# Numbering rows in a scratch tensor by partition first, and reading them back in four transfers in place of eight

## What was changed

Result rows get the number `k*T*P + p*T + t` (partition first) in place of `k*T*P + t*P + p`. So one partition's rows of consecutive tiles lie side by side, and a read-back of four tiles takes runs of 4 KB where one of two tiles took runs of 1 KB. The read-back is four transfers of 512 KB in place of eight of 256 KB, with a semaphore each. The additions and the stores stay as they are, in number and in order; only the semaphore that an addition waits for changes.

```diff
+    PICKED_TOGETHER = 4
@@
-        picked_in = [[sem(f"picked_in{t}_{k}") for k in range(K)] for t in range(0, T, 2)]
+        picked_in = [[sem(f"picked_in{t}_{k}") for k in range(K)] for t in range(0, T, PICKED_TOGETHER)]
@@ SyncE, after the last scatter has landed
-            for t in range(0, T, 2):
+            for g in range(0, T, PICKED_TOGETHER):
                 for k in range(K):
-                    sp.dma_start(picked[:, k, t:t + 2, :],
-                                 results_dram[(k * T + t) * P:(k * T + t + 2) * P, :].rearrange("(t p) d -> p t d", p=P)
-                                 ).then_inc(picked_in[t // 2][k], 16)
+                    sp.dma_start(picked[:, k, g:g + PICKED_TOGETHER, :],
+                                 results_dram[k * T * P:(k + 1) * T * P, :].rearrange(
+                                     "(p t) d -> p t d", p=P)[:, g:g + PICKED_TOGETHER, :]
+                                 ).then_inc(picked_in[g // PICKED_TOGETHER][k], 16)
             for t in range(0, T, 2):
                 sp.wait_ge(picked_added, K * (t + 2))
                 sp.dma_start(out[t:t + 2].rearrange("t p d -> p t d"), acc[:, t:t + 2, :]).then_inc(out_done, 16)
@@ GpSimd
-            pool.iota(rows_dest, pattern=[[P, K * T]], base=0, channel_multiplier=1).then_inc(rows_made, 1)
+            pool.iota(rows_dest, pattern=[[T * P, K], [1, T]], base=0, channel_multiplier=T).then_inc(rows_made, 1)
@@ VectorE
             for a in range(0, T, 2):
                 for k in range(K):
-                    dve.wait_ge(picked_in[a // 2][k], 16)
+                    dve.wait_ge(picked_in[a // PICKED_TOGETHER][k], 16)
```

## The program it belongs to

```
x = x + attention(layernorm(x), ctx, mask)
h = layernorm(x)
aff = sigmoid(h @ wa);  p, i = top_k(aff, 2);  p = p / sum(p)
routed = sum over the 2 chosen experts e of p * (gelu(h @ rg[e] + rgb[e]) * (h @ rw1[e] + rb1[e]) @ rw2[e] + rb2[e])
out = x + shared_experts(h) + routed
```

## Baseline

| what | value |
|---|---|
| timed executions | 139.19, 140.85, 140.5 us |
| span of the profiled execution | 140.0 us (its own device time is not listed beside it) |
| busy PE, DVE, ACT, POOL | 110.6, 71.6, 50.2, 69.8 us |
| DMA packets, bytes | 32600, 27.00 MB |
| chain that ended last, share of the span | DMA 38%, POOL 16%, issue 15%, PE 11% |
| read-back issues | 8 of 256 KB, median 5.4 us to landing |

### Profiler output for the unedited kernel

The page is one execution under the profiler, slowest core; times in us unless marked ns, Lnnn a source line. Parts: engine busy times, 40 slices in busy tenths (PEclk is TensorE's granted clock), DMA queues, the critical chain, the costliest instruction groups (busy, mean ns, idle before and its releaser), DMA issues.

```text
span 140.0 us, 2628 instructions
## 1 busy us (share of the span) xinstructions
PE 110.6 (79%) x573; PEld 87.7 (63%) x574; DVE 71.6 (51%) x250; ACT 50.2 (36%) x153; POOL 69.8 (50%) x124
## 2 busy tenths in 40 slices
PE   6999898898999999708997999997899999600000
PEld 6778677884444888606886888885788887300000
DVE  0794698678910225200457366666366666300492
ACT  3358735876030300002336255554245554200000
POOL 3448204792377777201024667647766777780000
PEclk9999999999999999555599999999999999975555
DMA  4999999999999989873123344434444520003995
GB/s 125 304 300 335 291 328 258 294 303 304 313 309 333 343 206 350 252 199 105 38 60 117 97 121 134 126 97 135 137 148 125 151 72 0 3 0 93 275 339 192
DMA packets 32600, 27.00 MB, mean 193 GB/s; under 512 B 2833, under 2 KB 31565, under 8 KB 32590
## 3 DMA queue, kind: packets, MB, share of 16 engines
q1 hardware_dynamic: 30334, 22.67, 57.3%
q0 software_dynamic: 2256, 4.22, 8.7%
HBM read 17.52 MB, written 11.32 MB: 206 GB/s over the span
## 4 chain that ended last, share of the span: by engine, by line
DMA 38%; POOL 16%; issue 15%; PE 11%; DVE 9%; SPq 3%; ACT 2%; POOLq 2%; DVEq 0%
DMA results_dram<-r_out,dest 26%; POOL slots_dram L407 10%; DMA xm_t<-results_dram 4%; PE bank L712 4%; DMA xs<-in_x_dram 3%; DVE stats L884 3%; DMA slots_dram<-rows,slot 3%; SPq L344 2%; POOL rstd L371 2%; DMA slots_in<-slots_dram 2%; POOL results_dram L428 2%; PE bank L699 2%; PE bank L477 1%; POOL dest L419 1%; POOLq L73 1%
## 5 line engine op out<-in xcount | busy, mean ns | idle before, releaser
L428 POOL DMA_INDIRECT results_dram<-r_out,dest x31 | 30.7, 990 | 22.6 <-issue 10.4
L712 PE MATMUL bank<-w_gu,slots_t 128*128 x124 | 34.4, 403 | 2.6 <-ACT slots_t L838 2.4
L1114 DVE TENSOR_TENSOR biased<-bank,bias_gu 128x256 f32<-128x256 f32 x31 | 13.1, 424 | 25.8 <-PE bank L712 25.8
L712 PEld LDWEIGHTS bank<-w_gu,slots_t 128*128 128x128 f32 x124 | 22.5, 202 | 5.7 <-issue 3.8
L845 ACT ACTIVATE r_gated<-biased 128x128 f32<-128x128 f32 x31 | 9.6, 309 | 30.4 <-DVE biased L1114 30.4
L407 POOL DMA_INDIRECT slots_dram<-rows,slot x16 | 15.6, 975 | 9.0 <-issue 4.6
L723 PE MATMUL bank<-w_d,r_yt 128*128 x62 | 18.6, 382 | 0.9 <-DVE r_yt L1134 0.9
L838 ACT COPY slots_t<-bank 128x256 f32<-128x256 f32 x31 | 11.6, 374 | 17.4 <-PE bank L699 17.3
L699 PE MATMUL bank<-ident,slots_in 128*128 128x128 f32 x62 | 12.7, 293 | 4.7 <-DMA slots_in<-slots_dram 4.7
L1125 DVE SCALAR_TENSOR_TENSOR r_y<-r_gated,slots_in,biased 128x128 f32<-128x128 f32 x31 | 10.9, 352 | 5.3 <-ACT r_gated L845 1.8
L723 PEld LDWEIGHTS bank<-w_d,r_yt 128*128 128x128 f32 x62 | 11.6, 190 | 2.9 <-issue 1.4
(11 more groups left out here) (109 smaller groups left out, 170.0 us busy)
## 6 DMA issues: line engine op xcount, KB each, us to landing
slots_dram<-empty SPq DMA_DIRECT2D x1, 3999.0 KB, 17.6
slots_in<-slots_dram SPq DMA_DIRECT2D x31, 129.0 KB, 2.1
w_gu<-in_L_ffn_rg_dram SPq DMA_DIRECT2D x8, 256.0 KB, 5.3
w_gu<-in_L_ffn_rw_dram SPq DMA_DIRECT2D x8, 256.0 KB, 6.0
w_d<-in_L_ffn_rw_dram SPq DMA_DIRECT2D x4, 512.0 KB, 5.7
xm_t<-results_dram SPq DMA_DIRECT2D x8, 256.0 KB, 5.4
bias_gu<-in_L_ffn_rgb_dram SPq DMA_DIRECT2D x2, 512.0 KB, 6.4
bias_gu<-in_L_ffn_rb_dram SPq DMA_DIRECT2D x2, 512.0 KB, 6.6
```

What stands on the lines that cost most here:

```text
L428: pool.indirect_dma_start(out=results_dram[:, :], out_offset=bass.IndirectOffsetOnAxis(ap=dest[:, c % RING:c % RING + 1], axis=0), in_=r_o ...
L712: mm = pe.matmul(bank[2 + c % 2][:, 0:2 * F], slots_t[:, c % 2, k, :], w_gu[:, k, bass.ds(e, 1), :], start=(k == 0), stop=(k == KC - 1))
L1114: dve.tensor_tensor(biased[:, c % 2, :], bank[2 + c % 2][:, 0:2 * F], bias_gu[:, bass.ds(e, 1), :].rearrange("p o f -> p (o f)"), ALU.add) ...
```

## Measured

Run time went up by 1.4%.

The kernel after takes 142.33 us (median of 8 runs), the kernel before 140.42 us (median of 8): a ratio of 1.014, with a 95% interval of 1.0102 to 1.0178. That is slower by about 2 us, less than 2%, and the interval excludes a ratio of 1.

What follows compares the result with a forecast made beforehand. It took the DMA engines to bound the last 13 us, VectorE close behind; coarser grain against hidden issues and possibly faster runs moved the end by -0.4 to +0.9 us, giving 140.4 us, between 138.4 and 142.1.

Steps and rivals of the forecast that it cites:

- the landing of the first MB: In the read-back: the first pair of tiles complete, and the first store issued, only after 1 MB, near 132.2 us.
- The fourteen additions behind it: On VectorE after the first MB: fourteen additions of 0.35 us, ending near 137.1 us if reads keep ahead.
- the rate: DMA in the read-back: the same 2 MB at 353 to 373 GB/s take 5.6 to 5.9 us, plus stores between.
- longer runs: In the read-back: runs of 4 KB may raise the rate; a tenth more lands the last read about 0.6 us earlier.
- grain: In the tail: first additions wait for 512 KB, not 256, starting about 0.7 us later; end moves -0.4 to +0.9 us.
- issues and scatters: Four read-back issues of about half a microsecond removed, giving next to nothing; scatters keep size and number, expected unchanged.
- strongest way to slower: Scatters to rows 8 KB apart land 0.1 us later in each of 31 tiles: about 144.0 us; slower by over 2%: 0.07.

## Afterwards

### Why the prediction was wrong

The forecast was no change, 140.4 us in a range of 138.4 to 142.1; measured were 142.33 us, a ratio of 1.014 (1.0102 to 1.0178). The step that failed is the landing of the first MB, the first two of the four reads: forecast about 5.0 us after the first read-back issue, measured 6.49 and 6.80 us. The fourteen additions behind it, 4.9 us forecast and 4.89 measured, then ended after 11.38 and 11.69 us, where the forecast had 9.9 to 11.2. All times below count from the first read-back issue, in us:

| kernel | long run of additions starts | last addition ends | tail ends |
|---|---|---|---|
| before, two profiles | 6.06, 5.73 | 10.25, 10.17 | 12.78, 12.75 |
| four transfers, old numbering | 5.68 | 10.48 | 13.0 |
| eight transfers, new numbering | 6.46 | 10.77 | 13.3 |
| after, two profiles | 6.49, 6.80 | 11.38, 11.69 | 13.9, 14.25 |
| after, 4 KB pieces in SBUF too | 6.32 | 11.10 | 13.7 |
| after, rows 9 KB apart | 5.18 | 9.98 | 12.56 |

With four transfers the long run waits for the first MB and has fourteen additions, with eight it waits for the third read, 768 KB, and has twelve.

**The main cause.** With partition-first numbers, rows that one transfer reads for neighbouring partitions lie 8 KB apart in the scratch tensor in place of 1 KB, and the reads slow down early in the read-back. This dip is 204 to 215 GB/s for two microseconds in both profiles of the kernel after, against 380 and 322 in the same two microseconds with the old numbering and the same four transfers. The first MB is complete 0.8 to 1.1 us later. The four coarse transfers put fourteen of the sixteen additions behind that point, and VectorE does them without a pause in 4.89 us, so the delay goes straight to the end. One unused row per partition, which makes the distance 9 KB, removed this dip (381 to 388 GB/s) and gave a tail of 12.56 us. The old numbering with four transfers and the distance of 9 KB were profiled once each.

**What failed: the rate.** The prediction let 2 MB pass at 353 to 373 GB/s in either numbering, with perhaps a tenth more, and so had the first MB complete after about 5 us. That rate was measured on other addresses; the new ones were taken as neutral. It also came from the two fastest microseconds of the tail before (129 to 130 and 135 to 136 us); between them the same profile moved only 236 to 330 GB/s, from 131.38 us on with stores among the reads (busy us of PE, PEld, DVE, ACT, POOL, then PEclk, DMA share, GB/s):

```profile
131.00:132.00 1.00, 0.00 (x0) 0.00 (x0) 0.36 (x2) 0.00 (x0) 0.00 (x0) 0.50 0.83 236
134.00:135.00 1.00, 0.00 (x0) 0.00 (x0) 1.00 (x5) 0.00 (x0) 0.00 (x0) 0.50 0.99 330
```

About 0.7 us of the miss is there with the old numbering too, where four transfers completed the first MB after 5.68 us.

**What failed: longer runs.** A gain of perhaps a tenth from runs of 4 KB was allowed for. Packets stayed under 2 KB, since the rows are apart on the SBUF side. With both sides contiguous the packets of the tail fell from 3296 to 1762, and after the dip the reads then moved 401 to 428 GB/s in slices of 0.45 us, against 382 to 391 in the kernel after; but the dip stayed (229 and 225 GB/s) and the tail took 13.7 us.

**What held: grain.** That the first pair of tiles is complete only after 1 MB, and that about fourteen additions of 0.35 us then run on, is what the trace shows (4.89 / 14 = 0.35 us). Priced alone, with the old numbering, it moved the last addition by 0.2 to 0.3 us and the end of the tail by 0.25 us, within the forecast of -0.4 to +0.9. The whole change moved the tail by 1.1 to 1.5 us.

**What held: issues and scatters.** Four issues less shortened the row of issues from 3.97 to 2.03 us, which the end doesn't show. The prediction's strongest way to slower had scatters to rows 8 KB apart land 0.1 us later in each of 31 tiles, for about 144.0 us; the loop over the slot tiles shows nothing of it. From the first read of a slot tile to the first read-back issue it took 67.3 and 65.2 us in two profiles before, 64.9 and 64.5 in two after. The distance slowed the reads, not the scatters.

**What stays open.** The tail accounts for 1.1 to 1.5 of the 1.9 us between the medians; the rest was not located, and with 2 us of spread ahead of the tail between profiles of one kernel it can't be. Why reads of rows 8 KB apart are slower was not measured, only that at 9 KB, with four transfers, they are not. Nor is 8 KB the only thing that brings a dip: the kernel before, with rows 1 KB apart and eight transfers, fell to 210 GB/s for a microsecond before its first store was issued. The kernel before against itself gave a ratio of 1.0108 (1.0027 to 1.0188). So the whole-kernel ratio with rows 9 KB apart, 1.0071 (1.0006 to 1.0136), shows neither a recovery nor a loss, and a second set of times of the kernel after, 1.0127 (0.995 to 1.0303), can't confirm the 1.014, which rests on one set of eight executions of each kernel. The slowdown and the recovery are shown in the tail. The Trainium skill, in "DMA: Bandwidth & Descriptors", section "Latency and other measured facts", reports copies that slow down as the row pitch in HBM grows through large powers of two (207 GB/s at 512 KiB, 103 at 4 MiB, 214 being full) and advises to pad the pitch by a few KiB; it calls its explanation by channels an inference. The traces here agree that padding helps, 204 to 215 GB/s at 8 KB and 381 to 388 with 1 KB of padding; a loss at so small a pitch the page does not list, and whether the cause is the same was not tested.

### What to carry to other kernels

A new layout of a scratch tensor is a new pattern of addresses: don't carry a transfer rate over from the old one, least of all from its fastest microseconds, and where partitions' rows come to lie 8 KB apart, as here, try a row of padding. Longer runs make larger packets only if both sides of the transfer have them; look at the packets. And before making transfers coarser, ask how much work of the next engine then waits behind the first data that is complete: here fourteen additions of 4.89 us, and a delay of 0.8 to 1.1 us ahead of them went to the end.

### What the runs showed of the hardware

- Reads of 1 KB pieces with partitions 8 KB apart, in four transfers, fell to 204 to 215 GB/s for about two microseconds, then recovered to 385 with the same transfers under way and no store yet; at 9 KB they ran at 381 to 388 in the same phase. Why the dip ends by itself is not known.
- The new numbering with eight transfers dips deeper, to 124 GB/s, than with four (204), yet its tail is shorter (13.3 against 13.9 us): its long run of additions starts at the same time (6.46 and 6.49 us after the first issue) and has two additions fewer.
- Rows 1 KB apart, read in eight transfers, dipped too (372, then 210 GB/s), and read in four they did not (380 and 322).
